# A two-layer transformer with routed experts on one core: a register read moved, first loads reordered, half of the late weight remainders on GpSimd, tile tables compared in bfloat16

## The chip, the cores and the metric

The kernel runs on one core of one Trainium2 chip. The metric is the device time of the whole program in microseconds (us), as the median of several executions. Engines are called as in the profile: PE is TensorE, DVE is VectorE, ACT is ScalarE, POOL is GpSimd, SP is SyncE. Float32 products are made in three terms: each operand is split into a rounded high part and a remainder (low = x - high), and high x high, high x low and low x high are summed.

## The reference

Eight batches of 256 tokens of width 256 go through two layers. What matters here is the feed-forward part of layer 1, a mixture of 16 experts, of which each token takes 6, and a shared expert.

```
x = x + ga * attention0(norm(x)); x = x + gb * ffn0(norm(x))      # layer 0, modulated by c
x = x + ga * attention1(norm(x))                                  # layer 1
scores = softmax(x_ @ gate_w.T);  topk_w, topk_ids = top_k(scores, 6), weights normalized
for each expert e:  out += combine[:, e] * (silu(x_ @ w1_e.T) * (x_ @ w3_e.T)) @ w2_e.T
out += swiglu(x_, shared weights)
x = x + gb * out
```

## The kernel before, in words

**Stages.** Layer 0 runs batch by batch in eight turns (`turn0`), with the layer-1 attention and routing of earlier batches mixed in as chains. A finishing stage (a loop of 24 positions `i`, tables `FIN_PE`, `FIN_DVE`, `FIN_ACT`) ends the feed-forward of batch 7 of layer 0 and takes batches 5 (B5) and 6 (A7) on. The last stage is one loop over steps `q`, in every engine's program alike: steps 0 to 31 are the shared expert, two halves for each of 16 tiles of 128 tokens, and steps 32 to 143 are the 112 tiles of the experts. Rows that belong to one expert lie together in memory, since GpSimd has sent them there (`send`, an indirect DMA per 128 rows and choice, L692; 12 for each batch). While the shared steps run, the chains of batches 6 and 7 (tables `SH_PE`, `SH_DVE`, `SH_ACT`) go on: attention, normalization, routing, and their places among the experts' rows (`place`, L1449).

**One step `q`** on PE is: transposes of tile q+2 (`xT`, L2090), the first product of q+1 (`gate_up`, L2031), the transposes of the hidden rows of q (`hid_back`, L2062), the second product of q-1 (`tile_down`, L2031). ACT makes the high part of the transposed tile (`x_high`, L1030), the tanh (L999), the high part of the hidden rows (L1007) and the output (L1022); DVE makes the low part of the tile (`x_low`, L1572), the gated product (L1368, L1371 or L1375) and the low part of the hidden rows (L1383, L1385). For an expert tile PE reads the expert's number from the table `TAB` into a register (`value_load`, L2123, a TENSOR_LOAD with two register instructions), ahead of the transposes of that tile and thus behind `tile_down` of the step before. The weight addresses of the products depend on that register (8 FUSED_REGOPS a tile).

**Weights.** The expert and shared weights are 32 halves of 128 x 608. Four of them are loaded and split early (`early`, on GpSimd). The other 28 lie over memory of layer 0. 22 of them, halves 10 to 31, are loaded when layer 0 has ended: ACT issues four DMAs (L1048) behind its wait for the residual of batch 7, ahead of its first step. One half a step, from q = 6 on, ACT makes the high part (`high_half`, L1033) and DVE the remainder (`low_half`, L1393). The last ten are loaded later: at q = 22 ACT waits until all rows are sent and issues the load of halves 4 to 9 (L1072). Their parts are made from q = 28 on (`LAST_AT`).

**The first loads.** SP keeps the rows of batch 5 in memory (`keep_rows`), waits for the residual of batch 7 of layer 0 (`L[0]["ffn"]["x_done"]`), and loads the first three tiles (L591), then the gate row of batch 7, then one tile for each that the shared expert has finished, each load followed by a wait for a finished tile and its store (L604). PE waits for the same residual ahead of its first transposes.

**Tables.** `tables`, `tables2` and `onehot` on DVE make the table of tiles, and compare the tiles' numbers with the first and last tile of each expert: two comparisons of 112 x 16 elements in float32 with bfloat16 output (L1488, L1490) and a subtraction in bfloat16 (L1492).

The order on each engine is that of the program, written out by hand. Only DMAs, and engines among each other, run in parallel, ordered by semaphores.

Of the kernel before, what the change touches and what calls it, by code (L numbers as in the profile page):

```python
# [25 lines left out]
P = 128  # L26
NB = 8
# [40 lines left out]
F_LT = F_ROW + NT  # L68
# [45 lines left out]
def route_constants():  # L114

    t = np.arange(P)
    b = np.zeros((P, 2 * P), np.uint16)
    b[:, 0:P] = np.where(t[:, None] < t[None, :], BF16_ONE, 0)
    b[:, P:2 * P] = BF16_ONE
    f = np.zeros((P, F_ALL), np.float32)  # L120
# [3 lines left out]
    f[:, F_ROW:F_ROW + NT] = np.arange(NT)  # L124
# [67 lines left out]
def adaln_two_layers(nc, x, consts, routeb, routef, padrows, cT, wmod, wq, wk, wv, wo, w13, w2, wk1, wv1, bcol1, wo1,  # L192
                     bo1, gate, moe, gate_rows, hs, xs, acc, out):
    ctx = ExitStack()
    with ctx:
# [57 lines left out]
        TRI1 = sb("rank_rows", [P, 2 * P], BF16)  # L253
# [18 lines left out]
        RAWS = [(0, SHH), (SHH, LATE_AT), (10, 14), (14, 18), (18, 24), (24, 32)]  # L272
# [126 lines left out]
        ld_late = [sem(f"ld_moe_late{i}") for i in range(len(LOTS))]  # L399
# [58 lines left out]
        def before(jf):  # L458
# [18 lines left out]
                   11: [("route", B5)], 12: [("softmax", A7)], 14: [("route2", B5), ("row_weights", B5)], 18: [("wo", A7), ("wo_add", A7)],  # L477
                   19: [("place", B5)], 20: [("mean2", A7)]}
# [26 lines left out]
        def _(sp):  # L505
# [76 lines left out]
            keep_rows(NB - 3)  # L582
            sp.wait_ge(L[0]["ffn"]["x_done"], NB)
# [61 lines left out]
        def _(po):  # L645
# [134 lines left out]
        def _(act):  # L780
# [265 lines left out]
            act.wait_ge(L[0]["ffn"]["x_done"], NB)  # L1046
            for n, (lo, hi) in enumerate(LOTS):
                act.dma_start(RAW[2 + n][:, :, 1, :], moe[:, lo:hi, :]).then_inc(ld_late[n], 16)  # L1048

            for q in range(-2, NSH + NT + 1):  # L1050
                if q + 2 < NSH and q % 2 == 0:
                    x_high((q + 2) // 2)
# [11 lines left out]
                if n is not None:  # L1064
                    lot = max(i for i, (lo, _) in enumerate(LOTS) if lo <= n)
                    act.wait_ge(ld_late[lot], 16)
# [17 lines left out]
        def _(dve):  # L1084
# [302 lines left out]
            lows = [0]  # L1387

            def low_half(n):

                lows[0] += 1
                dve.wait_ge(late_high, lows[0])
# [165 lines left out]
            residual0(NB - 1)  # L1558

# [14 lines left out]

            for q in range(-2, NSH + NT):
# [12 lines left out]
                if n is not None:  # L1588
                    low_half(n)
# [610 lines left out]
```

## Time and profile before

| what | value |
|---|---|
| median of three runs | 1036.85 us (1036.7 to 1039.92) |
| the profiled execution | 1047.91 us, its span 1046.2 us |
| PE busy | 895.1 us, 86% of the span |
| DVE busy | 701.9 us, 67% |
| ACT busy | 456.3 us, 44% |
| POOL busy | 451.4 us, 43% |
| the chain of waits that ended last, by line | PE L2031 21%, PE L2090 3%, PE L2062 3%, POOL L692 1%, DVE L1598 1% |
| DMA | 133.33 MB, mean 127 GB/s |

The profile is of one execution, which took some 11 us longer than the median of the others. Its times are in us from the start of the span. "Busy" is the time in which an engine had an instruction in work; a matmul's end is modelled, so that PE seems busy where matmuls only follow each other closely. The idle time that stands in brackets behind an instruction is that of its engine just before it, with what ended it. PEclk is the clock that TensorE was granted, as a share of 2.4 GHz; its lower level is half of that.

### The profile page before, as it was taken

The page shows a single profiled execution, that of the slowest core. Times are in us where ns is not written, and L with a number is a line of the kernel's source. Part 1 is how long each engine was busy: PE and PEld are TensorE (multiplying, and loading weights), DVE is VectorE, ACT ScalarE, POOL GpSimd, SP SyncE. Part 2 cuts the span into 40 slices and gives each one's busy share as a digit, 9 for nine tenths or more (in the row PEclk, how much of TensorE's full clock was granted, in tenths as well). Part 3 has the DMA queues.
Part 4 walks back from the last instruction along what each step waited for, and adds up shares of the span by engine and source line. Part 5 has one row for each costly group of instructions (what it writes and reads, how often), then busy time and mean ns, then how long its engine had stood idle before and what let it go on. Part 6 is the DMA issues. An engine that isn't in the chain of part 4 may idle for free. (4 is left out here: it accounts for less than half of the span.)

```text
span 1046.2 us, 21153 instructions
## 1 busy us (share of the span) xinstructions
PE 895.1 (86%) x6577; PEld 720.1 (69%) x6577; DVE 701.9 (67%) x2192; ACT 456.3 (44%) x1120; POOL 451.4 (43%) x479
## 2 busy tenths in 40 slices
PE   1688869999899999998999985977999999999950
PEld 0334656767667667676676675876889999999940
DVE  0673563765866858768679455688877777777738
ACT  0224315334363363443733541554655555555520
POOL 0133105142243563553525543435057667667640
PEclk9965988979999899899999996998899999999985
DMA  9892480831901110111011014733468777887767
GB/s 359 311 305 86 153 264 8 274 107 61 307 24 40 38 49 28 42 40 36 23 41 57 35 55 156 265 109 113 140 143 135 134 136 129 139 131 125 128 119 254
DMA packets 73049, 133.33 MB, mean 127 GB/s; under 512 B 8144, under 2 KB 63312, under 8 KB 71520
## 3 DMA queue, kind: packets, MB, share of 16 engines
q0 software_dynamic: 20736, 28.85, 16.0%
q1 hardware_dynamic: 42528, 50.69, 15.9%
q10 hardware_dynamic: 9680, 52.45, 15.3%
q8 instruction: 59, 0.97, 0.4%
q14 instruction: 46, 0.38, 0.1%
HBM read 96.27 MB, written 77.64 MB: 166 GB/s over the span
## 5 line engine op out<-in xcount | busy, mean ns | idle before, releaser
L775 POOL DMA_INDIRECT ffn_sums<-tile_y,tile_index x112 | 174.9, 1562 | 108.1 <-DMA ffn_sums<-tile_y,tile_index 46.9
L2031 PE MATMUL psum<-moe_weights,hT_ffn_high 128*128 (+1 forms) x576 | 135.2, 358 | 8.9 <-DVE hT_ffn_low L1572 8.7
L1257 DVE TENSOR_REDUCE minus_max<-psum 128x2 f32<-128x512 f32 (+1 forms) x192 | 119.1, 682 | 14.2 <-PE psum L1872 7.0
L692 POOL DMA_INDIRECT expert_rows<-token_rows,places x96 | 99.2, 1033 | 52.4 <-DVE places L1449 26.8
L663 POOL TENSOR_TENSOR hid_low<-hid,hid_high 128x256 fp32r<-128x256 f32 x64 | 47.0, 735 | 148.0 <-ACT hid_high L828 147.9
L2031 PE MATMUL psum<-moe_weights,hid_high 88*128 (+1 forms) x576 | 106.1, 307 | 0.0
L2031 PEld LDWEIGHTS psum<-moe_weights,hT_ffn_high 128*128 128x128 f32 x576 | 93.9, 195 | 15.6 <-issue 7.1
L999 ACT ACTIVATE hid<-psum 128x176 f32<-128x176 f32 x144 | 45.8, 318 | 91.4 <-PE psum L2031 86.5
L1328 DVE COPY ctx_raw<-psum 128x256 f32<-128x256 f32 x64 | 27.1, 424 | 81.8 <-PE psum L1927 81.5
L1368 DVE SCALAR_TENSOR_TENSOR hid<-hid,psum 128x176 f32<-128x176 f32 x144 | 48.3, 336 | 48.2 <-ACT hid L999 48.1
L2031 PEld LDWEIGHTS psum<-moe_weights,hid_high 88*128 88x128 f32 x576 | 79.7, 195 | 0.6 <-issue 0.5
L1572 DVE TENSOR_TENSOR hT_ffn_low<-psum,hT_ffn_high 128x256 fp32r<-128x256 f32 x128 | 54.2, 424 | 32.4 <-ACT hT_ffn_high L1030 32.3
L1867 PE MATMUL psum<-mask_bf,ident_bf 128*128 128x256 bf16 (+1 forms) x192 | 49.1, 327 | 28.9 <-DVE minus_max L1257 19.7
L2031 PE MATMUL psum<-moe_weights,hT_ffn_low 128*128 (+1 forms) x288 | 71.3, 329 | 0.0
L1627 PE MATMUL psum<-hT_ffn_high,w_high 128*128 128x256 f32 x256 | 60.2, 319 | 2.4 <-ACT hT_ffn_high L815 1.8
L721 POOL TENSOR_SCALAR_AFFINE_SELECT probs<-probs 128x512 f32<-128x512 f32 x64 | 39.8, 644 | 51.0 <-ACT probs L967 34.7
L2090 PE MATMUL psum<-ident,tile_rows 128*128 128x128 f32 x256 | 52.5, 288 | 10.3 <-DMA tile_rows<-rows_kept 6.1
L1007 ACT ACTIVATE hid_high<-psum 88x256 fp32r<-88x256 f32 x144 | 54.9, 381 | 13.5 <-PE psum L2062 13.1
L2062 PE MATMUL psum<-ident,hid 128*88 128x128 f32 x288 | 56.4, 278 | 4.6 <-DVE hid_low L1383 4.3
L1022 ACT ACTIVATE tile_y<-psum 128x256 f32<-128x256 f32 x112 | 43.1, 385 | 37.7 <-PE psum L2031 37.7
L2031 PE MATMUL psum<-moe_weights,hid_low 88*128 (+1 forms) x288 | 58.8, 286 | 0.0
L1030 ACT ACTIVATE hT_ffn_high<-psum 128x256 fp32r<-128x256 f32 x128 | 48.8, 381 | 17.2 <-issue 9.8
(269 smaller groups left out, 2232.7 us busy)
## 6 DMA issues: line engine op xcount, KB each, us to landing
expert_rows<-in_padrows ACTq DMA_DIRECT2D x8, 4608.0 KB, 25.4
tile_rows<-expert_rows SPq DMA_DIRECT2D x112, 144.0 KB
acc_rows<-ffn_sums SPq DMA_DIRECT2D x24, 256.0 KB, 6.1
ffn_sums<-in_padrows ACTq DMA_DIRECT2D x2, 2048.0 KB, 36.4
moe_raw<-in_moe ACTq DMA_DIRECT2D x3, 1216.0 KB, 7.0
moe_raw<-in_moe ACTq DMA_DIRECT2D x2, 1824.0 KB, 13.0
setup_area<-in_wmod SPq DMA_DIRECT2D x2, 1536.0 KB, 12.7
moe_raw<-in_moe ACTq DMA_DIRECT2D x1, 2432.0 KB, 26.6
```

Of the source, the lines that this page charges most:

```text
L692: po.indirect_dma_start(xs[:, :], bass.IndirectOffsetOnAxis(ap=IDX[par][:, tt, k:k + 1], axis=0), HR[:, par, tt, :], None).then_inc(sent[p ...
L775: po.indirect_dma_start(acc[i % SUMS][:, :], bass.IndirectOffsetOnAxis(ap=IX[:, i:i + 1], axis=0), YS[:, i % 4, :], None, compute_op=ALU.a ...
L1007: nc.scalar.activation(HH[q % 3][0:HK, :], BK[h_bank(q)][0:HK, 0:T], ACT.Copy, scale=0.5 if q < NSH else 1.0).then_inc(s["high"], 1)
L1030: nc.scalar.activation(HFH[:, u % 2, :], BK[a_bank(u)][:, 0:D], ACT.Copy).then_inc(s["x_high"], 1)
L1257: dve.tensor_reduce(to, B_MAX[gg].rearrange("p (r t) -> p r t", r=REP if u == 0 else 2), AX.X, ALU.max, negate=True).then_inc(s["max_done" ...
L1368: dve.scalar_tensor_tensor(hid, hid, 1.0, bank[:, 0:INNER], ALU.add, ALU.mult).then_inc(s["act1"], 1)
L1572: dve.tensor_tensor(HFL[:, u % 2, :], BK[a_bank(u)][:, 0:D], HFH[:, u % 2, :].bitcast(F32), ALU.subtract)\
L1627: ins = mm(out, w[wi], m[mi], start=first, stop=last)
L1867: mm(bank, IDB[:, :], spread(mk, 1, heads), start=True, stop=False, skip_group_check=True)
L2031: ins = mm(out, x(k, xs_), w(k, ws), start=(first and n == 0), stop=(last and n == 5), skip_group_check=True)
L2062: ins = nc.tensor.transpose(BK[h_bank(q)][0:HK, k * P:(k + 1) * P], HB[q % 3][:, k * HK:(k + 1) * HK], ident)
L2090: ins = nc.tensor.transpose(BK[a_bank(u)][:, k * P:(k + 1) * P], XT[:, u % 4, k * P:(k + 1) * P], ident)
```

## The change

It has four parts.

1. **The register read.** On PE, the read of the expert's number for tile i+2 stands behind `gate_up` (and the chains) of the step and ahead of `hid_back`, where it stood ahead of the transposes of that tile.
2. **The first loads.** SP loads the first three tiles without waiting for the residual of layer 0, ahead of `keep_rows`. The transposes of tile 0 on PE, its high part on ACT and its low part on DVE come ahead of, or beside, the last product and residual of layer 0; the waits for that residual on PE and ACT stand later. The DVE work of the finishing stage is reordered: the hidden rows of batch 7 come ahead of batch 6's output, residual and mean. The late weights are loaded by SP, in six lots in place of four, of four halves and at last two: each load waits until the lot before has landed, and they stand one by one between the tile loads. SP thus waits for lot n-1 ahead of issuing lot n, and behind it are queued the wait for a finished tile, its store, and the next tile's load.
3. **The remainders.** Of the 22 late halves the even ones get their remainder from GpSimd: five between the sends of batch 6 and of batch 7, six behind the sends of batch 7. DVE makes the odd ones. PE waits for both counts ahead of the first expert tile.
4. **The tables.** The tiles' numbers are stored in bfloat16 with the rank table, the expert's first and last tile are cast to bfloat16 (one CAST of 128 x 32), and both comparisons take bfloat16 operands.

```diff
@@ SP: first loads and late weights @@
-            keep_rows(NB - 3)
-            sp.wait_ge(L[0]["ffn"]["x_done"], NB)
...
+            def load_weights(n):
+                lo, hi = LOTS[n]
+                if n:
+                    sp.wait_ge(ld_late, 16 * n)
+                sp.dma_start(RAW[2 + n][:, :, 1, :], moe[:, lo:hi, :]).then_inc(ld_late, 16)
             for u in range(3):
                 load_shared(u)
+            keep_rows(NB - 3)
             gate_row(1, 0, NB - 1)
+            sp.wait_ge(L[0]["ffn"]["x_done"], NB)
+            load_weights(0)
             for u in range(3, NTT):
                 load_shared(u)
+                if u < 3 + len(LOTS) - 1:
+                    load_weights(u - 2)
@@ lots @@
-        RAWS = [(0, SHH), (SHH, LATE_AT), (10, 14), (14, 18), (18, 24), (24, 32)]
+        RAWS = [(0, SHH), (SHH, LATE_AT), (10, 14), (14, 18), (18, 22), (22, 26), (26, 30), (30, 32)]
@@ finishing stage on DVE @@
-                   ... 18: [("wo", A7), ("wo_add", A7)],
-                   19: [("place", B5)], 20: [("mean2", A7)]}
+                   ... 20: [("wo", A7)],
+                   22: [("place", B5), ("wo_add", A7)], 23: [("mean2", A7)]}
@@ POOL @@
+            def low_half(n):
+                po.wait_ge(late_high, n - LATE_AT + 1)
+                po.tensor_tensor(WALL[:, n, 1, :], raw_half(n), WALL[:, n, 0, :].bitcast(F32), ALU.subtract)\
+                    .then_inc(early_done, 1)
+            for n in range(LATE_AT, LATE_AT + 10, 2):
+                low_half(n)
             for k in range(TOPK):
                 send(B7, k)
+            for n in range(LATE_AT + 10, HALVES, 2):
+                low_half(n)
@@ ACT @@
-            act.wait_ge(L[0]["ffn"]["x_done"], NB)
-            for n, (lo, hi) in enumerate(LOTS):
-                act.dma_start(RAW[2 + n][:, :, 1, :], moe[:, lo:hi, :]).then_inc(ld_late[n], 16)
             for q in range(-2, NSH + NT + 1):
+                if q == -1:
+                    act.wait_ge(L[0]["ffn"]["x_done"], NB)
@@ DVE @@
-                at = spread(RFL[:, 0:NT].rearrange("p (i a) -> p i a", a=1), 2, EXP)
-                ends, starts = (spread(TE[:, i:i + 1, :], 1, NT) for i in (1, 2))
+                at = spread(TRI1[:, 2 * P:2 * P + NT].rearrange("p (i a) -> p i a", a=1), 2, EXP)
+                if n == 0:
+                    st(dve, dve.tensor_copy(SEL[:, :, :], TE[:, 1:3, :]))
+                ends, starts = (spread(SEL[:, i:i + 1, :], 1, NT) for i in (0, 1))
...
-            residual0(NB - 1)
+            x_low(0)
+            residual0(NB - 1)
...
-                    low_half(n)
+                    if n % 2:
+                        low_half(n, n - LATE_AT + 1)
@@ PE @@
+            xT(0)
             down0(NB - 1, HT - 1)
-            pe.wait_ge(L[0]["ffn"]["x_done"], NB)
             for q in range(-2, NSH + NT + 1):
+                if q == 0:
+                    pe.wait_ge(L[0]["ffn"]["x_done"], NB)
...
                 if NSH <= q + 2 < NSH + NT:
-                    if i == -2:
-                        pe.wait_ge(s["tab_ready"], 1)
-                    experts[i + 2] = pe.value_load(TAB[i + 2:i + 3, 1:2], min_val=0, max_val=EXP - 1)
                     xT(tile_of(q + 2))
...
+                if NSH <= q + 2 < NSH + NT:
+                    if i == -2:
+                        pe.wait_ge(s["tab_ready"], 1)
+                    experts[i + 2] = pe.value_load(TAB[i + 2:i + 3, 1:2], min_val=0, max_val=EXP - 1)
```

On SP the place is the end of layer 0 (`tile_rows<-rows_kept` are the tile loads, `moe_raw<-in_moe` the late weights, `ffn_sums<-shared_y` the stores). Before:

```order
63 L581 DMA route_tables<-in_routef 128x385
64 L546 DMA rows_kept<-token_rows 128x2x256
65 L591 DMA tile_rows<-rows_kept 128x256 x3
66 L540 DMA gate_b<-gate_rows 128x256
67 L591 DMA tile_rows<-rows_kept 128x256
68 L604 DMA ffn_sums<-shared_y 128x256
69 L591 DMA tile_rows<-rows_kept 128x256
```

And now:

```order
63 L581 DMA route_tables<-in_routef 128x273
64 L589 DMA tile_rows<-rows_kept 128x256 x3
65 L546 DMA rows_kept<-token_rows 128x2x256
66 L540 DMA gate_b<-gate_rows 128x256
67 L596 DMA moe_raw<-in_moe 128x4x608
68 L589 DMA tile_rows<-rows_kept 128x256
69 L596 DMA moe_raw<-in_moe 128x4x608
70 L614 DMA ffn_sums<-shared_y 128x256
71 L589 DMA tile_rows<-rows_kept 128x256
72 L596 DMA moe_raw<-in_moe 128x4x608
```

The three tile loads moved ahead of `rows_kept`, and each of the next tile loads has a weight load of 1216 KB right behind it on the same queue.

On DVE the place is the end of the finishing stage (`hid` are the hidden rows of batch 7, `r_place` and `places` the places of batch 5, `xn_attn` and the first `residual` batch 6's output, `rope_tmp` the last residual of layer 0). Before:

```order
758 L1517 SCALAR_TENSOR_TENSOR xn_attn<-psum,softmax,bo 128x256 x2
759 L1524 TENSOR_TENSOR xn_attn<-xn_attn,gate_b 128x512
760 L1525 TENSOR_TENSOR residual<-residual,xn_attn 128x512
761 L1232 SCALAR_TENSOR_TENSOR hid<-hid,psum 128x256
762 L1233 TENSOR_TENSOR hid<-hid,psum 128x256
763 L1444 TENSOR_TENSOR r_place<-psum,route_base 128x32
```

And now:

```order
760 L1536 SCALAR_TENSOR_TENSOR xn_attn<-psum,softmax,bo 128x256 x2
761 L1252 SCALAR_TENSOR_TENSOR hid<-hid,psum 128x256
762 L1253 TENSOR_TENSOR hid<-hid,psum 128x256
763 L1461 TENSOR_TENSOR r_place<-psum,route_base 128x32
764 L1462 TENSOR_TENSOR r_place<-r_place,r_selected 128x32
765 L1464 MAX r_places<-r_place 128x8 x2
766 L1466 TENSOR_SCALAR places<-r_places 128x16
767 L1543 TENSOR_TENSOR xn_attn<-xn_attn,gate_b 128x512
768 L1544 TENSOR_TENSOR residual<-residual,xn_attn 128x512
```

Right behind them, still on DVE:

```order
769 L1125 BN_STATS bn1f<-residual 128x6 x2
770 L1127 BN_AGGR mv1f<-bn1f 128x2
771 L1128 BN_AGGR mv1f<-bn1f 128x2
772 L1589 TENSOR_TENSOR hT_ffn_low<-psum,hT_ffn_high 128x256
773 L1166 TENSOR_TENSOR rope_tmp<-psum,gate_b_ffn 128x512
774 L1171 TENSOR_TENSOR residual<-residual,rope_tmp 128x512
```

The last hidden rows of batch 7 now come ahead of batch 6's gate product and residual, and tile 0's low part ahead of the last residual.

On PE the place is one expert tile (`tile_rows` are `xT`, the 128x352 products are `gate_up`, `ident,hid` is `hid_back`). Before:

```order
1720 L2031 MATMUL psum<-moe_weights,hid_low 128x256 x2
1721 L2123 TENSOR_LOAD tile_table
1722 L2123 ISA x2
1723 L2090 MATMUL psum<-ident,tile_rows 128x128 x2
1724 L2031 ISA
1725 L2031 MATMUL psum<-moe_weights,hT_ffn_high 128x352
```

And now:

```order
1728 L2053 ISA
1729 L2053 MATMUL psum<-moe_weights,hT_ffn_high 128x352
1730 L2053 MATMUL psum<-moe_weights,hT_ffn_low 128x352 x2
1731 L2159 TENSOR_LOAD tile_table
1732 L2159 ISA x2
1733 L2084 MATMUL psum<-ident,hid 88x128 x2
```

The read and its two register instructions moved from between `tile_down` and `xT` to between `gate_up` and `hid_back`; their number is the same.

## Rows read from the trace of the kernel before

**Rows 1.** Windows: stretch, its length, busy us (x instructions) by engine, PEclk, DMA share, GB/s

```profile
640.28:748.30 108.02, 85.97 (x543) 80.83 (x544) 77.78 (x231) 52.95 (x143) 41.60 (x40) 0.85 0.52 179
748.30:1007.20 258.90, 254.29 (x1805) 239.45 (x1803) 190.09 (x792) 148.88 (x457) 171.58 (x110) 0.99 0.75 129
```

**Rows 2.** Timeline of PE, 635 to 652 us: start, duration, instruction [idle before <-releaser]

```profile
635.62 0.58 PE L1686 MATMUL psum<-w_hadamard_high,hid_high 128*128 128x256 f32 x1 [2.14 <-POOL hid_low L663]
...
638.60 0.58 PE L1686 MATMUL psum<-w_hadamard_high,hid_high 128*128 128x256 f32 x1 [1.33 <-POOL hid_low L663]
...
644.50 0.66 PE L2090 MATMUL psum<-ident,tile_rows 128*128 128x128 f32 x2 [4.26 <-DMA tile_rows<-rows_kept]
648.42 1.54 PE L2031 MATMUL psum<-moe_weights,hT_ffn_high 128*128 128x352 f32 x4 [3.26 <-DVE hT_ffn_low L1572]
...
650.35 1.06 PE L1614 MATMUL psum<-ident,xn 128*128 128x128 f32 x4
```

**Rows 3.** Timeline of DVE and ACT, 640 to 650 us

```profile
640.28 0.69 DVE L1146 TENSOR_TENSOR rope_tmp<-psum,gate_b_ffn 128x512 f32<-128x512 f32 x1 [2.99 <-PE psum L1686]
...
641.73 5.75 ACTq L1048 DMA_DIRECT2D moe_raw<-in_moe  x4
...
647.53 0.39 ACT L1030 ACTIVATE hT_ffn_high<-psum 128x256 fp32r<-128x256 f32 x1 [9.78 <-issue]
...
648.29 0.74 DVE L1105 BATCH_NORM_STATS2 bn1a<-residual 128x6 f32<-128x256 f32 x2
```

**Rows 4.** Timeline of PE, 668 to 677 us

```profile
669.67 0.69 PE L2090 MATMUL psum<-ident,tile_rows 128*128 128x128 f32 x2 [1.81 <-DMA tile_rows<-rows_kept]
670.00 1.52 PE L2031 MATMUL psum<-moe_weights,hT_ffn_high 128*128 128x352 f32 x4
...
675.98 0.88 PE L2031 MATMUL psum<-moe_weights,hT_ffn_high 128*128 128x352 f32 x4
```

**Rows 5.** Source L1393, 660 to 782 us: count, duration ns min/median/max, starts, form

```profile
L1393 DVE TENSOR_TENSOR moe_weights<-moe_raw,moe_weights x31: 759/792/804, 674.7 to 779.6; 128x608 fp32r<-128x608 f32 x31
```

**Rows 6.** Timeline of PE at 689.88 us

```profile
689.88 0.80 PE L1614 MATMUL psum<-ident,xn 128*128 128x128 f32 x4 [2.95 <-DVE xn L1119]
```

**Rows 7.** Timeline of POOL, 708 to 731 us

```profile
709.28 0.96 POOL L692 DMA_INDIRECT expert_rows<-token_rows,places  x1 [15.34 <-DVE places L1449]
...
722.31 2.76 POOL L692 DMA_INDIRECT expert_rows<-token_rows,places  x1 [0.30 <-issue]
```

**Rows 8.** Timeline of ACT at 730.28 us

```profile
730.28 0.32 ACT L999 ACTIVATE hid<-psum 128x176 f32<-128x176 f32 x1 [3.80 <-DMA expert_rows<-token_rows,places]
```

**Rows 9.** Tile tile_onehot: the DVE instructions that write it

```profile
L1488 DVE TENSOR_TENSOR tile_onehot<-route_tables,tile_ends x1: 2008/2008/2008, 716.4 to 716.4; 128x1792 bf16<-128x1792 f32 x1
L1492 DVE TENSOR_TENSOR tile_onehot<-tile_onehot,tile_y x1: 1078/1078/1078, 731.6 to 731.6; 128x1792 bf16<-128x1792 bf16 x1
```

**Rows 10.** Source L2123 (the register read), 780 to 1000 us

```profile
L2123 PEldq TENSOR_LOAD <-tile_table x99: 297/335/535, 780.2 to 999.7; - x99
```

**Rows 11.** Windows: one step with fixed addresses, 16 matmuls

```profile
741.78:743.93 2.15, 2.15 (x18) 1.98 (x16) 2.12 (x7) 1.44 (x4) 0.00 (x0) 1.00 0.26 69
```

**Rows 12.** Source L2123, one read

```profile
L2123 PEldq TENSOR_LOAD <-tile_table x1: 333/333/333, 907.9 to 907.9; - x1
```

**Rows 13.** Source L2088, the wait behind that read

```profile
L2088 PEldq EVENT_SEMAPHORE  x1: 51/51/51, 908.6 to 908.6; - x1
```

**Rows 14.** Source L2060, the wait ahead of one hid_back

```profile
L2060 PEldq EVENT_SEMAPHORE  x1: 51/51/51, 905.0 to 905.0; - x1
```

**Rows 15.** Timeline of PE, the transposes of that hid_back

```profile
905.67 0.38 PE L2062 MATMUL psum<-ident,hid 128*88 128x128 f32 x2
```

**Rows 16.** Timeline of DVE at 600.31 us, beside POOL's hid_low of 600.21 to 600.93

```profile
600.31 1.17 DVE L1525 TENSOR_TENSOR residual<-residual,xn 128x512 f32<-128x512 f32 x1
```

**Rows 17.** Tile moe_weights: POOL's remainders of the early halves

```profile
L680 POOL TENSOR_TENSOR moe_weights<-moe_raw,moe_weights x4: 1458/1468/1477, 212.4 to 423.9; 128x608 fp32r<-128x608 f32 x4
```

**Rows 18.** The page's DMA issues: KB each, median us to landing

```profile
moe_raw<-in_moe ACTq DMA_DIRECT2D x3, 1216.0 KB, 7.0
```

More of the change, by code:

```diff
@@ L67 @@
 F_ROW = F_TOK + NB * TT
-F_LT = F_ROW + NT
+F_LT = F_ROW
 F_STEP = F_LT + EXP * EXP
@@ L252, in adaln_two_layers @@
         HL = [sb(f"hid_low{i}", [P, T], F32R) for i in range(3)]
-        TRI1 = sb("rank_rows", [P, 2 * P], BF16)
+        TRI1 = sb("rank_rows", [P, 2 * P + NT], BF16)
         RF = sb("route_base", [P, F_ROW])
@@ L398, in adaln_two_layers @@
         LOTS = RAWS[2:]
-        ld_late = [sem(f"ld_moe_late{i}") for i in range(len(LOTS))]
+        ld_late = sem("ld_moe_late")
         ld_last, ld_route, rows_ready = (sem(n) for n in ("ld_moe_last", "ld_route", "rows_ready"))
@@ L1065, in _ @@
                     lot = max(i for i, (lo, _) in enumerate(LOTS) if lo <= n)
-                    act.wait_ge(ld_late[lot], 16)
+                    act.wait_ge(ld_late, 16 * (lot + 1))
                     high_half(n)
@@ L1385, in tile_low, with low_half @@
                     dve.tensor_tensor(HL[q % 3][0:HK, :], ps, hi, ALU.subtract).then_inc(s["low"], 1)
[L1387 to L1392, printed above, removed]
+            def low_half(n, made):
+                dve.wait_ge(late_high, made)
                 dve.tensor_tensor(WALL[:, n, 1, :], raw_half(n), WALL[:, n, 0, :].bitcast(F32), ALU.subtract)\
@@ L1573, in x_low @@
                     .then_inc(s["x_low"], 1)
+            x_low(0)
+            residual0(NB - 1)
             for q in range(-2, NSH + NT):
-                if q + 2 < NSH and q % 2 == 0:
+                if -2 < q < NSH - 2 and q % 2 == 0:
                     x_low((q + 2) // 2)
@@ L1588, in _ @@
                 if n is not None:
-                    low_half(n)
+                    if n % 2:
+                        low_half(n, n - LATE_AT + 1)
                 if q - NSH in LAST_AT:
-                    low_half(LATE_AT - 1 - LAST_AT.index(q - NSH))
+                    made = LAST_AT.index(q - NSH)
+                    low_half(LATE_AT - 1 - made, NLATE + made + 1)
             dve.wait_ge(gates_stored, 16 * (2 + NB))
@@ L2117, in _ @@
                 i = q - NSH
-                if q + 2 < NSH and q % 2 == 0:
+                if q == 0:
+                    pe.wait_ge(L[0]["ffn"]["x_done"], NB)
+                if -2 < q < NSH - 2 and q % 2 == 0:
                     xT((q + 2) // 2)
+                if NSH <= q + 2 < NSH + NT:
+                    xT(tile_of(q + 2))
+                if i == -1:
+                    pe.wait_ge(late_low, NLATE // 2)
+                    pe.wait_ge(early_done, 2 * SHH + NLATE // 2)
+                if i == LAST_USED:
+                    pe.wait_ge(late_low, NLATE // 2 + LATE_AT)
+                if 0 <= q + 1 < NSH + NT:
+                    gate_up(q + 1, experts.get(i + 1))
+                for what, b in SH_PE.get(q, ()):
+                    chain(what, b)
                 if NSH <= q + 2 < NSH + NT:
@@ L2123, in _ @@
                     experts[i + 2] = pe.value_load(TAB[i + 2:i + 3, 1:2], min_val=0, max_val=EXP - 1)
-                    xT(tile_of(q + 2))
-                if i == -1:
-                    pe.wait_ge(late_low, NLATE)
-                if i == LAST_USED:
-                    pe.wait_ge(late_low, HALVES)
-                if 0 <= q + 1 < NSH + NT:
-                    gate_up(q + 1, experts.get(i + 1))
-                for what, b in SH_PE.get(q, ()):
-                    chain(what, b)
                 if 0 <= q < NSH + NT:
```

6 lines of the change are left out of this document (3 added, 3 removed).

## The prediction

> **What bounds the kernel now.** I read first the busy shares by stretch, then the chain of waits and PE's timeline at each gap of the middle stretch, then what DVE, ACT and POOL did there. Layer 0 (up to 640 us) is touched at its end alone. The reader is to see two different stretches. The experts' tiles are full: PE is busy 254.3 of 258.9 us. The 108 us before them are not, with 86 us of PE at a granted clock of 0.85 [rows 1]. Four places make the difference.
>
> *The start.* PE waits 2.14 and 1.33 us for hidden rows of batch 7, then 4.26 and 3.26 us until the first product at 648.42; its next step, the transposes of batch 6, begins at 650.35 [rows 2]. Layer 0's last product ends at 640.28. At 641.73 the residual is done, and only then are the first tiles loaded. ACT issues four weight loads for 5.75 us, and so makes the high part of tile 0 only at 647.53; DVE's next work begins at 648.29 [rows 3].
>
> *The fifth tile.* Its load is late by 1.81 us, and then PE runs at the lower of its two clock levels: four products take 1.52 us, which take 0.88 a little later [rows 4].
>
> *DVE.* A remainder costs it 0.79 us [rows 5], and PE's longest gap up to the places of batch 7 is 2.95 us, for a normalization on DVE [rows 6].
>
> *The sends of batch 7.* POOL waits 15.34 us for their places, begins at 709.28 and does twelve of them, ten of about 1 us and two long ones, the longer of 2.76. ACT waits the last 3.80 us for the rows to land and goes on at 730.28 [rows 7, 8]. The two long ones fall on the two comparisons, of 2.01 us each, while a subtraction of the same size takes 1.08 [rows 9].
>
> *The experts' tiles.* The read comes every 2.240 us (98 intervals in 219.5 us) and takes 0.30 to 0.54 us [rows 10]. The same step with fixed addresses takes 2.15 us [rows 11]. A read begins at 907.9 and the next wait behind it stands at 908.6, so it holds PE's sequencer 0.7 us [rows 12, 13]. At its new place the sequencer is some 0.65 us ahead: it passes the wait at 905.0, and the matmuls begin at 905.67 [rows 14, 15].
>
> **The change part by part.** The sum is made on the profiled execution.
>
> *First loads.* The three tiles are loaded around 608 us instead, so tile 0's parts are made beside the last product. The last hidden rows no longer stand behind 1.4 us of gate and residual and the place work, so of the 3.5 us of gaps I take 3.1 back: the last product ends at 637.2. Then DVE does tile 0's low part (0.43), the residual (1.45, as 640.28 to 641.73), and the mean and normalization of 1.7 us that it did from 648.29 on: batch 6's transposes start at 641.1 and not at 650.35. Gain 9.2. Bounds: 6.5 if no gap closes, 10 if all do and DVE is never late. Cover: the weights' issue is now SP's, and SP has only small work there. The first lot must be in at q = 6, over 20 us later. If DVE is late, batch 6's mean is what PE waits for next.
>
> *The fifth tile.* Its load is no longer behind four weight lots at once. Gain 1.8 for the gap and 1.3 for two groups at the lower clock, 3.1; bounds 0 and 3.1. What is queued behind SP's new waits is the store of a finished tile and the next tile's load.
>
> *Remainders.* Eleven leave DVE, six of them before the places of batch 7: 6 x 0.79 = 4.7 us at most. Not all were on the path, and POOL's own can hold DVE back: a residual that takes 0.69 elsewhere took 1.17 with POOL in a subtraction [rows 16]. POOL needs 1.47 us for each [rows 17], five in its wait of 15.34 us, six behind the sends, where 18 us remain until the first expert tile. I take 2.5. Bounds: 4.7, and a loss of 2.7 if DVE waits out all five. The Trainium skill (SBUF — State Buffer, the section on doors and contention) has the pair of ports that DVE and GpSimd share as an exclusive lock, held for the whole instruction, if DVE reads two operands in SBUF. By it the loss of 2.7 would stand in the sum; the trace agrees in kind, with 1.17 us, but most DVE work there reads PSUM.
>
> *Tables.* One CAST is added, about 0.2 us. The comparison reads one element 16 times. The rows allow 1.08 or 2.01; I take 2.01, since that row has the same pattern and the other has plain runs. So the sends stay as they are. Bounds: 0, and 3.6 if both long sends shrink to 0.96. The Trainium skill (Vector Engine (DVE) Microarchitecture Reference, section 5.1) reports that one element read 16 times by a two-source op with 2-byte operands ran at one element a cycle. By that the comparison gains nothing, by the subtraction's row 1.9 us in all; no row here has this pattern in bfloat16.
>
> *Is it carried?* ACT's go-on at 730.28 hangs on the places by twelve sends, so all that comes before the places is carried, 14.8 us. What DVE saves between the places and q = 22 lengthens ACT's wait instead.
>
> *The read.* The number of sequencer instructions is the same. What goes is that the read stood between DVE's last hidden rows (which `tile_down` waits for) and the next tile's transposes. Of 0.09 us between 2.240 and 2.15 I take 0.036 a tile, since the sequencer's own list still fills most of the period: 112 x 0.036 = 4.0. Bounds: 0 and 10.1.
>
> Nothing else moves: the first expert tiles' waits for loads and the tail stay. Sum: 9.2 + 3.1 + 2.5 + 0 + 4.0 = 18.8 us off 1047.9. The median stands 11 us below that execution, and the same 18.8 off 1036.85 is 1018.0. All worst ends give 3.8 off, 1033; all best ones 31.5 off, 1005.
>
> **The rivals.** (a) *Comparison halved, read fully paid back*: 1.9 for the sends and 6.1 more for the tiles, 26.8 off, 1010. For it: PE's step with fixed addresses. Against: the sequencer's unchanged list.
>
> (b) *The port pair decides*: the remainders lose 2.7 where I have a gain of 2.5, so 13.6 off, 1023. For it the 1.17 us, against it DVE's operands in PSUM.
>
> (c) *SP's queue takes the place of the old wait.* A lot lands after 7.0 us [rows 18], and a shared tile some 5.1 us (the products of tiles 4 and 5 start 5.98 us apart [rows 4], with about 0.9 of it for the lower clock). If each lot holds the next tile's load, five tiles are late by 1.9 us and the fifth tile's gain is gone: 18.8 - 3.1 - 9.5 = 6.2 off, 1031. Against it: that figure is from lots that shared the engines.
>
> (d) *The read is dearer at its new place*, and the kernel slower. The sequencer is 0.65 us ahead there, the read holds it 0.7, the longest reads 0.9. If the array then stands still for 0.2 us ahead of `hid_back` in each tile, because no lead is built up over the six products behind it, that costs 22 us against 14.8: 7.6 slower, 1044. It decides from 0.13 us a tile on. Against it: moving the read also takes 0.7 us out of the place ahead of the transposes, which should come back as lead.
>
> (e) The change not doing what it says is not seen; the program has the read, the loads and the remainders where the words put them.
>
> **How the numbers follow.** Forecast 0.50, (a) 0.15, (b) 0.15, (c) 0.12, (d) 0.08. The likeliest gives 1018.0. The range of 1008 to 1031 takes in (a), (b) and (c) and leaves out (d) and the ends. About 0.3%, or 3.1 us, is what a measurement of this kernel can tell from no change. Faster: all but (d), less 0.01 for (c) going further, 0.91. Same 0.03, slower 0.06.
>
> **What would show it.** Right: batch 6's transposes at about 641, no gap before the fifth tile, places of batch 7 near 694, twelve sends over 17 us with two still near 2.5, comparisons of 2.0 us, ACT's wait for the sends longer than 3.8, the first expert tile near 733, and a read every 2.20 us. Wrong: tile loads landing behind weight lots, DVE remainders or residuals of over 1.2 us beside POOL's, PE idle ahead of `hid_back`, or reads at 2.15 or over 2.30 us.

## The result and the profile after

The changed kernel takes 1033.68 us (median of 19 runs, 1028.59 to 1038.86) against 1040.4 us (19 runs, 1035.54 to 1048.81) for the kernel before on the same chips. The ratio is 0.9925 with a 95% interval of 0.9902 to 0.9949: 7.8 us off, 5.3 to 10.2, where I forecast 18.8. The 1018.0 that I forecast was also counted from the median of three runs before, 1036.85; with 19 runs the kernel before stands 3.5 us higher.

Two executions of the same code differ by several microseconds in layer 0 alone (DVE's places of batch 4 stand at 574.06 us before and at 569.04 in read_alone, whose code is the same up to there). So I set the traces side by side from a mark inside it, those places (574.06 us before, 572.00 after). In us from that mark:

| kernel | first product | ninth tile's transposes | places of batch 7 | first expert tile | expert tiles |
|---|---|---|---|---|---|
| before | 74.4 | 121.6 | 134.8 | 171.9 | 261.5 |
| changed | 64.5 | 111.5 | 128.2 | 168.5 | 255.0 |

(The last column runs from the first expert tile's transposes to the last product.) Ten microseconds are won at the first product and 6.4 in the expert tiles. Of the ten, 3.4 reach the first expert tile. That last figure is the roughest: read_alone below differs from before only by the register read and reached the tile at 168.6, and read_back, which differs from the changed kernel in the same way, at 165.6. So one trace against another can tell some 3 us at this place and no less. The profiled executions took from 8.7 us less (loads_alone) to 8.8 us more (remainders_alone) than the median of their kernel. The page and the windows after, to set beside [rows 1]:

```profile
PE 889.2 (86%) x6577; PEld 719.5 (70%) x6577; DVE 701.1 (68%) x2182; ACT 454.0 (44%) x1120; POOL 465.5 (45%) x490
634.76:740.49 105.73, 84.53 (x524) 80.16 (x524) 76.07 (x217) 51.03 (x139) 57.68 (x53) 0.85 0.53 176
740.49:995.50 255.01, 251.10 (x1822) 240.74 (x1820) 192.03 (x801) 148.81 (x461) 171.57 (x110) 1.00 0.74 132
```

DVE has 10 instructions less (eleven remainders gone, one CAST of 0.18 us added) and POOL 11 more, yet DVE's busy time fell by 0.8 us only, where 11 remainders of 0.79 are 8.7. So some 8 us have come in from elsewhere; the rows below show 6.7 of them as waiting inside three DVE instructions. PE's timeline shows its gaps in the middle stretch, against [rows 2, 4, 6]:

```profile
636.52 0.91 PE L2053 MATMUL psum<-moe_weights,hT_ffn_high 128*128 128x352 f32 x4 [1.75 <-DVE hT_ffn_low L1589]
639.62 1.09 PE L1636 MATMUL psum<-ident,xn 128*128 128x128 f32 x4 [1.88 <-DVE xn L1139]
...
676.06 0.69 PE L2112 MATMUL psum<-ident,tile_rows 128*128 128x128 f32 x2 [2.35 <-DMA tile_rows<-rows_kept]
...
689.84 1.51 PE L2053 MATMUL psum<-moe_weights,hT_ffn_high 128*128 128x352 f32 x4 [4.07 <-DVE hT_ffn_low L1589]
...
727.71 1.51 PE L2053 MATMUL psum<-moe_weights,hT_ffn_high 128*128 128x352 f32 x4 [4.44 <-DVE hT_ffn_low L1589]
```

The start is as forecast: the first two gaps are short, and batch 6's transposes come 8.7 us earlier from the mark (67.6 for 76.3). Three new gaps follow; the 2.98 us that PE waited before behind the sends (until 731.82) are 0.89 now. Ahead of the second and third, DVE was held. The timelines of POOL and DVE there:

```profile
681.48 7.23 POOL L777 TENSOR_TENSOR moe_weights<-moe_raw,moe_weights 128x608 fp32r<-128x608 f32 x5
718.49 8.09 POOL L777 TENSOR_TENSOR moe_weights<-moe_raw,moe_weights 128x608 fp32r<-128x608 f32 x5
```

```profile
682.80 0.34 DVE L1391 TENSOR_TENSOR hid<-hid,psum 128x176 f32<-128x176 f32 x1
683.40 0.42 DVE L1403 SCALAR_TENSOR_TENSOR hid_low<-psum,hid_high 88x256 fp32r<-88x256 f32 x1 [0.27 <-ACT hid_high L1028]
...
685.21 4.16 DVE L1410 TENSOR_TENSOR moe_weights<-moe_raw,moe_weights 128x608 fp32r<-128x608 f32 x1 [1.29 <-ACT moe_weights L1054]
...
721.95 3.31 DVE L1511 TENSOR_TENSOR tile_onehot<-tile_onehot,tile_y 128x1792 bf16<-128x1792 bf16 x1
725.30 1.93 DVE L1410 TENSOR_TENSOR moe_weights<-moe_raw,moe_weights 128x608 fp32r<-128x608 f32 x1
```

POOL's first five remainders run back to back, 7.23 us in all. DVE's instructions that read PSUM keep their 0.34 and 0.42 us beside them. Its own remainder, with both operands in SBUF, begins in the third of the five and ends at 689.37, 0.66 us behind the last of them: 4.16 us in place of 0.79 [rows 5]. Behind the sends the subtraction takes 3.31 in place of 1.08 [rows 9], and the remainder after it 1.93.

The first new gap is a late load. The chain of waits has it as its longest piece, and SP's timeline shows what stood ahead of it:

```profile
667.81 8.21 DMA tile_rows<-rows_kept
```

```profile
665.61 0.38 SPq L596 DMA_DIRECT2D moe_raw<-in_moe  x1
...
667.81 0.76 SPq L589 DMA_DIRECT2D tile_rows<-rows_kept  x1
...
675.19 0.38 SPq L596 DMA_DIRECT2D moe_raw<-in_moe  x1
```

The eighth tile's load was issued 2.2 us behind a weight lot, and that lot landed only by 675.19, when SP could issue the next. The fifth tile's gap is gone; its like stands at the eighth, 2.35 for 1.81 us.

The tables and the sends, against [rows 7 to 9]:

```profile
L1507 DVE TENSOR_TENSOR tile_onehot<-rank_rows,r_selected x1: 2025/2025/2025, 707.2 to 707.2; 128x1792 bf16<-128x1792 bf16 x1
```

```profile
708.22 1.84 POOL L702 DMA_INDIRECT expert_rows<-token_rows,places  x1 [0.30 <-issue]
...
712.90 3.04 POOL L702 DMA_INDIRECT expert_rows<-token_rows,places  x1 [0.30 <-issue]
```

```profile
720.64 0.32 ACT L1020 ACTIVATE hid<-psum 128x176 f32<-128x176 f32 x1 [4.83 <-DMA expert_rows<-token_rows,places]
```

The comparison in bfloat16 takes 2.03 us, as long as in float32, and two sends are still long. ACT waits 4.83 us for the sends, 3.80 before.

### The profile page after: what moved, and what is told of

The parts are those of the page before. It is cut to its first block and busy times, and to the rows that moved or that the text cites. A ratio compares the mean times of both kernels' runs of the same rounds, so it can differ in the third digit from the quotient of the medians.

```text
span 1033.9 us, 21156 instructions
## 1 busy us (share of the span) xinstructions
PE 889.2 (86%) x6577; PEld 719.5 (70%) x6577; DVE 701.1 (68%) x2182; ACT 454.0 (44%) x1120; POOL 465.5 (45%) x490
## 5 line engine op out<-in xcount | busy, mean ns | idle before, releaser
L2053 PE MATMUL psum<-moe_weights,hT_ffn_high 128*128 (+1 forms) x576 | 133.0, 354 | 15.2 <-DVE hT_ffn_low L1589 15.1
L2053 PE MATMUL psum<-moe_weights,hid_high 88*128 (+1 forms) x576 | 110.1, 313 | 0.0
L2053 PEld LDWEIGHTS psum<-moe_weights,hid_high 88*128 88x128 f32 x576 | 82.8, 191 | 3.5 <-issue 0.4
L1649 PE MATMUL psum<-hT_ffn_high,w_low 128*128 128x256 f32 x256 | 55.5, 301 | 0.0
L2112 PE MATMUL psum<-ident,tile_rows 128*128 128x128 f32 x256 | 50.4, 278 | 5.9 <-DMA tile_rows<-expert_rows 3.5
```

The lines of the kernel that those rows point to most:

```text
L1649: ins = mm(out, w[wi], m[mi], start=first, stop=last)
L2053: ins = mm(out, x(k, xs_), w(k, ws), start=(first and n == 0), stop=(last and n == 5), skip_group_check=True)
L2112: ins = nc.tensor.transpose(BK[a_bank(u)][:, k * P:(k + 1) * P], XT[:, u % 4, k * P:(k + 1) * P], ident)
```

## The experiments

The theory after the first look had three parts: POOL's row of remainders holds DVE until the row ends; the late load moved rather than went; the read is worth what the period shows. Fourteen kernels tell them from their rivals.

**The read, undone and alone.** read_back makes this edit in the changed kernel, read_alone the reverse one in the kernel before:

```diff
                 if NSH <= q + 2 < NSH + NT:
+                    if i == -2:
+                        pe.wait_ge(s["tab_ready"], 1)
+                    experts[i + 2] = pe.value_load(TAB[i + 2:i + 3, 1:2], min_val=0, max_val=EXP - 1)
                     xT(tile_of(q + 2))
...
-                if NSH <= q + 2 < NSH + NT:
...
-                    experts[i + 2] = pe.value_load(TAB[i + 2:i + 3, 1:2], min_val=0, max_val=EXP - 1)
```

> The changed kernel with the register read at its old place. If the read is worth what the period of the expert tiles shows (2.193 against 2.245 us): read every 2.24 us, 5.8 us slower than the changed kernel, ratio to before 0.998. Rival (the period fell for another reason, with an earlier start of the stage): still 2.19 to 2.20 us, ratio 0.9925.

Measured: ratio 1.0002 (0.9975 to 1.0029), expert tiles in 261.0 us in place of 255.0. Their period, the mean of the last hundred intervals between the tiles' transposes, is 2.242 (2.244 before, 2.193 in the changed kernel).

> The kernel before with only the register read moved. Theory: everything up to the first expert tile as before (tile 0 of the experts near 746), read every 2.19 us, 5.8 us faster, ratio 0.9944. Rival (the read's move pays only together with the rest): ratio 0.999 or above.

Measured: 0.9952 (0.9924 to 0.9979), expert tiles in 255.5 us, period 2.195. Alone or last, the read is worth 6 us in the traces. By the ratios it is 5.0 us alone and 8.0 last (0.9925 to 1.0002), each with an interval of 3 to 4 us to either side, so that the two agree.

**The first loads alone** (the kernel before, with SP's order and lots, the early work on tile 0, and DVE's order at the end of layer 0: item 2 of the change and nothing else).

> The kernel before with the second part of the change alone (first loads, SP's six lots, DVE's order at the end of layer 0); all remainders on DVE, comparisons in float32, the read at its old place. Theory: same marks as all_on_dve up to the first expert tile (165 from batch 4's places, against 168.6 and 171.9 in two traces without it), read every 2.24 us; 5 us faster than before, ratio 0.995. Rival (the stage gives nothing in the end): first expert tile at 168 or later, ratio 1.000.

Measured: 0.9922 (0.9889 to 0.9956), 8.1 us off. First expert tile at 158.5; the eighth tile was late by 0.70 us only in this execution, which was 8.7 us faster than the median of its twelve runs.

**The remainders alone.** The kernel before with item 3 of the change.

> The kernel before with the third part alone: eleven remainders on POOL, five in a row ahead of the sends of batch 7, six behind them. Theory 1 (a DVE instruction with two SBUF operands waits for the end of POOL's row): a DVE remainder or the table's subtraction takes over 3 us at one or both rows, first expert tile no earlier than before, ratio 1.000 to 1.005. What I forecast for this part was 2.5 us less, ratio 0.9976; the worst of its range was 2.7 us more.

Measured: 1.0052 (1.0028 to 1.0075), 5.4 us slower. The row, the DVE remainder and PE's gap are those of the changed kernel:

```profile
693.03 7.22 POOL L766 TENSOR_TENSOR moe_weights<-moe_raw,moe_weights 128x608 fp32r<-128x608 f32 x5
```

```profile
696.69 4.23 DVE L1400 TENSOR_TENSOR moe_weights<-moe_raw,moe_weights 128x608 fp32r<-128x608 f32 x1 [1.29 <-ACT moe_weights L1043]
```

```profile
701.40 1.51 PE L2040 MATMUL psum<-moe_weights,hT_ffn_high 128*128 128x352 f32 x4 [4.12 <-DVE hT_ffn_low L1579]
```

The subtraction took 3.27 us, and the first expert tile stood at 176.9, 5.0 us behind that of before and 8.3 behind that of read_alone. So the gain that I forecast for this part was a loss. The three parts alone make -5.0 - 8.1 + 5.4 = -7.7 us for the change's 7.8. That they meet so closely is luck: each has 2.4 to 3.5 us to either side, the fourth part was not run alone, and taken away from the changed kernel one at a time the parts are worth other amounts (the read 8.0 us, the remainders a loss of 1.7, see all_on_dve).

**A longer row.**

```diff
-            for n in range(LATE_AT, LATE_AT + 10, 2):
-                low_half(n)
             for k in range(TOPK):
                 send(B7, k)
-            for n in range(LATE_AT + 10, HALVES, 2):
+            for n in range(LATE_AT, HALVES, 2):
                 low_half(n)
```

> The changed kernel with all of POOL's eleven remainders behind the sends of batch 7, so that the row ahead of the sends is gone and the one behind them holds nine or ten. A dose of the suspected cost. Theory 1: no 4 us remainder before the places; behind the sends DVE's subtraction of the tables is held to the end of the row or its first break, 8 to 11 us where it was 3.31, and the first expert tile comes 4 to 8 us later than in the changed kernel; ratio 0.997 to 1.000. Rival A (one POOL instruction holds DVE once): the subtraction stays at 2.6 us or less, and the time falls, ratio 0.990.

Measured: 0.9981 (0.9958 to 1.0003), some 5.8 us above the changed kernel by the ratios, first expert tile at 172.5. POOL, DVE and PE, one line each:

```profile
712.32 14.30 POOL L777 TENSOR_TENSOR moe_weights<-moe_raw,moe_weights 128x608 fp32r<-128x608 f32 x10
```

```profile
715.78 11.79 DVE L1509 TENSOR_TENSOR tile_onehot<-tile_onehot,tile_y 128x1792 bf16<-128x1792 bf16 x1
```

```profile
728.88 1.51 PE L2051 MATMUL psum<-moe_weights,hT_ffn_high 128*128 128x352 f32 x4 [11.61 <-DVE hT_ffn_low L1587]
```

Ten remainders in a row, and a subtraction of 1.08 us lasts 11.79: it begins in the third and ends 0.95 us behind the tenth (726.62). That one POOL instruction holds DVE once (rival A) is out. The places came at 125.4 without the first row, 2.8 us earlier.

**Breaks in the row.**

```diff
                 po.wait_ge(late_high, n - LATE_AT + 1)
+                po.wait_ge(early_done, 2 * SHH + (n - LATE_AT) // 2)
```

> The changed kernel, each POOL remainder waits for the one before it to have ended, so that the row has a break between every two. Theory 1: the DVE remainder of 4.16 us and the subtraction of 3.31 us shrink to at most 1.5 us more than their own 0.79 and 1.08 us, so 2.3 and 2.6; PE's gap of 4.07 us shrinks to about 2; the time falls by 3 to 4 us, ratio to before about 0.989. Rival A (each POOL instruction holds DVE once whatever stands between them, the 4.16 us come from elsewhere): both stay over 3 us, ratio 0.9925. Rival B (breaks too short to let DVE in): the same as A in time, but the start of DVE's instruction is still held to the row's end.

Measured: 0.9918 (0.9889 to 0.9947). The wait leaves 0.14 us between two remainders, and DVE gets in:

```profile
677.47 8.37 POOL L778 TENSOR_TENSOR moe_weights<-moe_raw,moe_weights 128x608 fp32r<-128x608 f32 x5
```

```profile
680.88 2.00 DVE L1411 TENSOR_TENSOR moe_weights<-moe_raw,moe_weights 128x608 fp32r<-128x608 f32 x1 [1.29 <-ACT moe_weights L1055]
...
715.97 1.08 DVE L1512 TENSOR_TENSOR tile_onehot<-tile_onehot,tile_y 128x1792 bf16<-128x1792 bf16 x1
717.09 1.95 DVE L1411 TENSOR_TENSOR moe_weights<-moe_raw,moe_weights 128x608 fp32r<-128x608 f32 x1
```

The durations came out as expected, with the places at 125.5 and the first expert tile at 162.4, but the time did not: 0.0007 below the changed kernel is 0.7 us, with some 4 us to either side, so that neither nothing nor the expected 3 to 4 us is ruled out. The changed kernel's trace is also not typical of every execution: with the same POOL code, read_back's first row happened to pause for 1.2 us ahead of its fifth remainder, and DVE's took 1.10 us; behind the sends its subtraction took 2.87.

**All remainders on DVE.** POOL's loops are taken out, DVE makes every late half, and PE waits for DVE's count alone.

> The changed kernel with all 22 late remainders on DVE again. Theory 1 (a row of POOL subtractions holds a DVE instruction with two SBUF operands until the row has a break): no remainder over 0.80 us, no 4 us gap ahead of the ninth tile's products, the table's subtraction 1.08 us in place of 3.31; against that six more remainders of 0.79 us before the places. Places of batch 7 at 698 to 700 (700.15 in the changed kernel), first expert tile some 3 us earlier than its 740.5, time 2 to 4 us below the changed kernel, ratio to before about 0.989 to 0.991. Rival (late tile loads and the low clock ate the gain, POOL's help was worth its 0.79 us each): first expert tile 3 to 5 us later, ratio 0.996.

Measured: 0.9909 (0.9881 to 0.9937). No remainder over 0.80 us, the subtraction 1.08, places at 127.7, first expert tile at 165.2. The time is 1.7 us below the changed kernel's by the ratios, with nearly 4 us to either side. The eighth tile is late by more than in any other trace:

```profile
682.67 0.69 PE L2101 MATMUL psum<-ident,tile_rows 128*128 128x128 f32 x2 [3.88 <-DMA tile_rows<-rows_kept]
```

What DVE's own 0.79 us are worth is read against one_row, where POOL makes none ahead of the places and DVE six fewer. The places are 2.3 us later here, of which the late tile makes 0.8 (3.88 for 3.06); tables_later, with all remainders on DVE too, has them 0.9 us later, of which 0.3 (3.37 for 3.06). That leaves 0.6 to 1.5 us for the six: most of their 4.7 us was not on the path.

**The lots later**, on all_on_dve:

```diff
+            LOAD_AT = [3, 4, 5, 8, 9]
             for u in range(3, NTT):
                 load_shared(u)
-                if u < 3 + len(LOTS) - 1:
-                    load_weights(u - 2)
+                if u in LOAD_AT:
+                    load_weights(LOAD_AT.index(u) + 1)
```

> All remainders on DVE, and the fifth and sixth weight lots issued one and two tile loads later, so that the load of the eighth tile has no lot right ahead of it on SP's queue. Theory 2 (the late load did not go, it moved from the fifth tile to the eighth, where it costs 2.0 to 3.9 us in four traces): no gap ahead of the eighth tile's transposes, places of batch 7 some 3 us earlier from batch 4's places (124.7 in place of 127.7), time 3 us below all_on_dve, ratio to before 0.988. Rival (the sends of batch 6 fill the DMA engines, and the load is late whatever stands ahead of it): the gap stays over 1.5 us, ratio 0.991.

Measured: 0.9892 (0.9845 to 0.9940). The late load is gone, places at 125.2, and a known gap comes in its place [rows 6]:

```profile
674.80 0.63 PE L1626 MATMUL psum<-ident,xn 128*128 128x128 f32 x4 [2.94 <-DVE xn L1130]
```

The time is 1.8 us below all_on_dve by the ratios, within their intervals. loads_and_lots makes the same edit in loads_alone.

> The second part alone with the fifth and sixth lot one and two tile loads later, to tell how much of the first loads' gain the late load of the eighth tile takes. In loads_alone that load happened to be late by 0.70 us only (2.0 to 3.9 in five other traces). Theory: no gap there, PE's wait for the normalization of batch 7 near 2.9 us in its place, first expert tile at 158 to 162, ratio 0.990 to 0.992, so 1 to 2 us from loads_alone at most. Rival (the whole of the late load was on the path): 3 us below loads_alone and more, ratio 0.989 or less.

Measured: 0.9897 (0.9867 to 0.9928), so 2.6 us below loads_alone by the medians' ratios, within their intervals. A load was late by 1.60 us here too, at the seventh tile, and the normalization's 2.93 us came behind it; the first expert tile stood at 164.3. Moving two lots moves the late load about; whether it costs 0 or 3 us stays open.

**The tables later**, on all_on_dve:

```diff
-                  19: [("from_start", B7)], 21: [("past_end", B7)], 23: [("onehot", B7)]}
+                  23: [("from_start", B7)], 25: [("past_end", B7)], 27: [("onehot", B7)]}
```

> All remainders on DVE, and the two comparisons and the subtraction of the tables moved behind the sends (steps 23, 25 and 27 in place of 19, 21 and 23). Theory 3 (the two long sends are the comparisons'): twelve sends of about 1.0 us, 15.2 us in all in place of 18.2; ACT goes on 3 us earlier. Of it 2 to 3 us reach the first expert tile, if DVE's three instructions (5.1 us) fit behind; ratio 0.988. Rival (DVE is what the steps after 22 wait for, so the comparisons cost there what they gave): sends 15.2 us, the first expert tile no earlier, ratio 0.991.

Measured: 0.9869 (0.9824 to 0.9914). The twelve sends take 15.26 us, none over 1.3, and ACT goes on at 145.4 from the mark, 3.2 us before all_on_dve. The first expert tile is 0.8 us earlier (164.5). Behind the wait, DVE's comparison and PE:

```profile
721.22 2.03 DVE L1497 TENSOR_TENSOR tile_onehot<-rank_rows,r_selected 128x1792 bf16<-128x1792 bf16 x1
```

```profile
724.55 1.51 PE L2042 MATMUL psum<-moe_weights,hT_ffn_high 128*128 128x352 f32 x4 [1.40 <-DVE hT_ffn_low L1579]
```

In the trace the rival holds: most of it is given back where PE waits for DVE. The ratios lean the other way, 4.2 us below all_on_dve, with intervals that overlap. So whether this edit pays by itself stays open.

> Both edits, on the kernel with all remainders on DVE. If the two gains are separate, 5 to 6 us below all_on_dve: ratio to before 0.985 to 0.986. Rival: the places come earlier and the sends shorter, but the steps between q = 22 and the first expert tile are as late as before, ratio 0.989 to 0.991.

Measured: 0.9872 (0.9824 to 0.9920), places at 124.8, first expert tile at 162.1. In the traces the two gains add, 2.4 us of lots_later and 0.7 of tables_later to 3.1, but the 5 to 6 us that I had expected are not there; the ratios of the three versions do not tell them apart.

**Two versions of POOL's share.** breaks_and_lots joins the edits of breaks and lots_later. between_sends puts the first five remainders singly between batch 6's sends and gives the other six to DVE, with the later lots.

> The changed kernel with breaks between POOL's remainders and the two later lots. By theories 1 and 2 together: no gap ahead of the eighth tile's transposes, no DVE instruction held over 2.3 us; ratio 0.987. Rival (the eighth tile's gap hid PE's wait for the normalization of batch 7, which comes in its place as in lots_later, 2.9 us): no more than 1 us from the lots, ratio 0.990.

Measured: 0.9929 (0.9903 to 0.9956); no late load, longest DVE remainder 1.95 us, places at 125.4, first expert tile at 162.6. The places are earlier than in the changed kernel, the time is not.

> A version meant to beat both: the changed kernel with the two later lots, POOL's first five remainders singly between the sends of batch 6, where DVE can wait for one at most, and the other six on DVE. Theory: no DVE remainder over 2.3 us, none of 4; the places of batch 7 at 124 to 125 from batch 4's places (128.2 in the changed kernel), ratio 0.986. Rival (DVE's remainders were never on the path, since PE waits for the attention and the normalization of batch 7): places as in lots_later, 125.2, ratio 0.989.

Measured: 0.9911 (0.9879 to 0.9943), places at 127.7, a miss. Single POOL remainders hit DVE remainders of 2.58 and 1.28 us and a residual of 1.88 us, all in front of batch 7's normalization, for which PE then waited 4.69 us.

**The comparisons in the wait**, with all remainders on DVE and the lots later:

```diff
-                  19: [("from_start", B7)], 21: [("past_end", B7)], 23: [("onehot", B7)]}
+                  22: [("from_start", B7), ("past_end", B7)], 24: [("onehot", B7)]}
```

> A version meant to beat both, from what tables_later showed: all remainders on DVE, the two later lots, both comparisons at the end of step 22, where DVE is idle for 3 to 5 us until ACT goes on behind its wait for the sends, and the subtraction at step 24. Theory: eleven sends of about 1.0 us and at most one longer, ACT goes on 2 to 3 us earlier than in lots_later, and the 4 us of comparisons lie in the wait: first expert tile at 160 from batch 4's places (162.8 in lots_later, 162.1 in lots_and_tables), ratio 0.986. Rival (PE's low clock behind the wait and DVE's work there set the time whatever stands in the wait): 162 or later, ratio 0.989.

Measured: 1026.53 us, ratio 0.9858 (0.9818 to 0.9898). DVE and ACT:

```profile
709.98 2.03 DVE L1498 TENSOR_TENSOR tile_onehot<-rank_rows,r_selected 128x1792 bf16<-128x1792 bf16 x1
712.04 2.03 DVE L1500 TENSOR_TENSOR tile_y<-rank_rows,r_selected 128x1792 bf16<-128x1792 bf16 x1
```

```profile
715.68 0.32 ACT L1011 ACTIVATE hid<-psum 128x176 f32<-128x176 f32 x1 [5.41 <-DMA expert_rows<-token_rows,places]
```

Both comparisons end before ACT goes on, one send is long (1.87 us), and the first expert tile comes at 159.7. This version is faster than both kernels; its interval lies just below that of the changed one (0.9898 and 0.9902). With six runs it is not told apart from tables_later and lots_and_tables, and it is the lowest of fourteen, so a new measurement may well give less.

## Why the prediction was wrong

The sign was right and the size was not: 7.8 us for 18.8. By the parts alone the 11 us lie in *Remainders* with 7.9 (a gain of 2.5 forecast, a loss of 5.4 measured), in *First loads* with *The fifth tile* with 4.2 (12.3 forecast, 8.1 measured), and *The read* gives 1.0 back. Taken out of the changed kernel, the remainders cost 1.7 us only, which makes 4.2 for them, and all_on_dve's 9.5 us for a forecast of 16.3 leaves 6.8 to the rest. The measurement does not decide between the two accounts; in both, the remainders went the other way than forecast, clear of zero alone (2.9 to 7.8 us lost) and not so in the changed kernel.

- **Remainders: the step that failed.** I took a gain of 2.5 us and 2.7 us as the worst loss, which is five POOL remainders waited out (7.4 us) less 4.7 us that DVE saves. First, the six remainders behind the sends were priced at nothing. There the row held DVE's subtraction and its remainder (3.31 for 1.08 us, 1.93 for 0.79), and PE waited 4.44 us. From ACT's go-on to the first expert tile it is 19.0 to 20.0 us in the three traces with such a row of four or five (the changed kernel, remainders_alone, read_back), 26.7 in one_row, and 13.9 to 16.8 in the nine without, leaving out the three that move the tables. Second, the saving is not 4.7 us: 0.6 to 1.5 by the places, since most of DVE's 0.79 us were in its idle time. Third, I gave a hold ahead of the sends little weight, from a residual of 1.17 us for 0.69 beside one `hid_low` [rows 16], a POOL instruction that stood alone. But DVE waits for the end of a row (4.16, 4.23, 3.31, 3.27, 2.87 and 11.79 us). "Most DVE work there reads PSUM" is true, and those instructions did pass, but the DVE remainders themselves have two SBUF operands and stood ahead of the tile's low part, for which PE waits. The Trainium skill (SBUF — State Buffer, section Who interferes with whom) has the second one blocked for the whole of the other's instruction. The traces agree for POOL instructions with a break between them (2.00 and 1.95 us) and go beyond it for a row without one. Rival (b) was this mechanism, priced at 5.2 us off the forecast; it measured 7.9 alone and 4.2 in the changed kernel.
- **The fifth tile.** Its own gap went, as said, but a load stood behind a lot at the eighth, late by 0.7 to 3.9 us in all seven traces that keep the change's order of lots. With the lots later it was in time in five, and in a sixth the seventh tile's was late by 1.6. This is rival (c), for one tile in place of five. Of the 3.1 us that I took for this term, nothing was set aside for a load that is late elsewhere.
- **First loads.** Right: 9.9 us at the first product, 8.7 at batch 6's transposes, for 9.2.
- **Is it carried?** The step from the places to ACT's go-on was right (from the mark 156.2 before, 148.6 after, 7.6 us, for places 6.6 us earlier). What it left out lies on both sides of it: ahead of the places 3.3 us of the 9.9 were lost, and behind the go-on 4.1 of the 7.6, by the comparison above to the held subtraction and remainder. Nor had I allowed that a gap that goes uncovers the next: batch 7's normalization came back with 2.94 us as soon as the load was in time.
- **Tables.** Right: 2.03 us for 2.01 in bfloat16, two long sends, 17.9 us for the twelve. The bound of 3.6 us was a slip: the long sends took 2.33 and 2.76 us before, and both at 0.96 give 3.2.
- **The read.** Right mechanism, term too small: 6.0 to 6.4 us in the traces for 4.0, 0.051 a tile (2.244 less 2.193) in place of 0.036. Rival (d) is out.
- **The rivals as a list.** (b) and (c) touch different engines and can both hold. I gave each a chance of its own and let the range end at (c) alone.

Open: how much of the first loads' 8.1 us arrives with the rest (all_on_dve less read_alone leaves 4.5, with overlapping intervals), what share of the 11 us is the remainders', and whether breaks, which bring the places 2.6 us earlier in the trace, gain any time: eight runs can't tell 3 us from none.

## What to carry to other kernels

When work is handed from DVE to POOL, look at what POOL will do without a break: a row of SBUF subtractions held a DVE instruction with two SBUF operands for the rest of the row, so that the worst case is the row and not one instruction. Price every row, also one that stands where the engine seems free. Take the price of moved work from the idle time of the engine that it leaves; 0.79 us of busy time may be worth nothing. Work that disturbs POOL's sends belongs into a wait that is there anyway, which gave the lowest median here.

## What the runs showed of the hardware that was not expected

- POOL's subtractions follow each other so closely (ten in 14.30 us) that DVE, waiting since the third, was let in by none of the seven boundaries. A break of 0.14 us is enough; then it is POOL that is held (2.7 us for a remainder of 1.49, beside a subtraction of 1.08).
- PE's granted clock over the stretch from the end of layer 0 to the first expert tile differs between executions of nearly the same code: 0.84 before and 0.87 in read_alone, 0.85 in the changed kernel and 0.87 in read_back; it was 0.91 in loads_alone. Behind the 4.07 us gap it was 0.50, the lower level, from 689.8 to 691.5, and four products took 1.51 us, for 0.88 at the higher. Behind gaps of 2.2 us both occur: 1.51 us at 703.54 in the changed kernel (2.25 us of gap), 0.89 at 704.46 in breaks (2.23).
